# Second attention: the turn of the weights as a product with a diagonal of inverse sums

**Profile.** One profiled execution on the slowest core, in us unless ns is written; L12 is line 12 of the kernel. 1 busy time (PEld: TensorE's weight loads), 2 busy tenths in 40 slices (PEclk: granted clock), 3 DMA queues, 4 the chain that ended last, 5 costly groups with the idle time before them and its releaser, 6 DMA issues. The chain is left out here.

```text
span 328.8 us, 6602 instructions; the slowest of 8 cores (322.0 to 328.8 us)
## 1 busy us (share of the span) xinstructions
PE 302.2 (92%) x2397; PEld 142.3 (43%) x2397; DVE 252.0 (77%) x414; ACT 218.2 (66%) x391; POOL 113.0 (34%) x177
## 2 busy tenths in 40 slices
PE   6999899799999999999999998699978998989993
PEld 2434223122333323333223322255757674779982
DVE  0579969679988999889999940137999862999964
ACT  2551358579888888888888899511475772888751
POOL 2500000000100344123431440005566640599972
PEclk9999969989999999999999999959997999999999
DMA  4183204404322000000000000004900000063000
GB/s 130 28 265 113 77 19 127 109 3 144 112 86 66 5 2 4 1 2 0 2 2 1 3 0 2 3 0 119 263 2 0 3 0 1 3 191 98 2 2 16
DMA packets 19404, 16.51 MB, mean 50 GB/s; under 512 B 3064, under 2 KB 17288, under 8 KB 19272
## 3 DMA queue, kind: packets, MB, share of 16 engines
q1 hardware_dynamic: 18268, 15.63, 16.0%
q10 hardware_dynamic: 1104, 0.46, 0.6%
HBM read 12.74 MB, written 3.28 MB: 49 GB/s over the span
## 5 line engine op out<-in xcount | busy, mean ns | idle before, releaser
L437 DVE TENSOR_REDUCE neg_parts<-ps 128x2 f32<-128x1024 f32 x128 | 151.6, 1218 | 17.3 <-PE ps L566 16.9
L352 ACT ACTIVATE e_ring<-ps 128x1024 f32<-128x1024 f32 x128 | 130.5, 1026 | 35.7 <-PE ps L579 32.6
L595 PE MATMUL ps<-e_ring,v_stage 128*32 128x256 f32 x1024 | 83.7, 401 | 1.5 <-ACT e_ring L352 1.5
L566 PE MATMUL ps<-k_stack,q_stack 48*128 48x512 bf16 x256 | 50.4, 391 | 2.7 <-DMA q_stack<-qk_rows 2.3
L579 PE MATMUL ps<-q_stack,k_stack 50*128 50x512 bf16 x256 | 51.1, 396 | 1.6 <-DVE neg_parts L437 1.3
L579 PEld LDWEIGHTS ps<-q_stack,k_stack 50*128 50x128 bf16 x256 | 12.3, 93 | 56.1 <-issue 39.9
L595 PEld LDWEIGHTS ps<-e_ring,v_stage 128*32 128x32 f32 x1024 | 20.6, 109 | 35.4 <-issue 31.2
L236 POOL TENSOR_TENSOR o_sum<-o_split 128x72 f32<-128x72 f32 x15 | 4.7, 314 | 82.7 <-ACT o_split L338 82.7
L1336 POOL TENSOR_TENSOR act_lo<-act,act_hi 128x256 fp32r<-128x256 f32 x30 | 23.5, 805 | 2.2 <-ACT act_hi L1365 2.2
L517 PE MATMUL ps<-warm 128*128 128x512 bf16 x73 | 22.8, 439 | 1.2 <-DVE warm L372 1.2
L566 PEld LDWEIGHTS ps<-k_stack,q_stack 48*128 48x128 bf16 x256 | 12.4, 94 | 26.3 <-ACT e_ring L352 8.7
(11 more groups left out here) (227 smaller groups left out, 518.0 us busy)
## 6 DMA issues: line engine op xcount, KB each, us to landing
qk_rows<-parts SPq DMA_DIRECT2D x24, 128.0 KB, 1.9
w_raw<-in_L_ffn_W_up SPq DMA_DIRECT2D x6, 512.0 KB, 5.5
w_raw<-in_L_ffn_W_down SPq DMA_DIRECT2D x6, 256.0 KB, 5.8
k_stack<-qk_rows SPq DMA_DIRECT2D x14, 96.0 KB
q_stack<-qk_rows SPq DMA_DIRECT2D x14, 96.0 KB
parts<-in_L_ffn_W_up SPq DMA_DIRECT2D x4, 256.0 KB, 3.4
w_qkv<-in_L_ffn_qkv_w SPq DMA_DIRECT2D x3, 256.0 KB, 3.9
expert_sel<-in_expert_sel SPq DMA_DIRECT2D x1, 768.0 KB, 5.9
```

What stands on the lines that cost most here:

```text
L352: nc.scalar.activation(e_ring[:, i % E_RING], slot(S_ITEM[i]), ACT.Exp).then_inc(z["e_done"], 1)
L437: v.tensor_reduce(neg_parts[:].rearrange("p r t c a -> p (r t c) a")[:, at, :], slot(M_ITEM[b]), AX.X, ALU.max, negate=True).then_inc(z["m ...
L566: m = mm(slot(item)[:, a, :], q_stack[rows, pair, q0:q0 + P], k_stack[rows, pair, 512 * c:512 * c + 512], start=True, stop=True)
L595: m = mm(ps[row:row + 32, O_BANK + u % 2, at], v_stage[:, kt, 2 * (u // 2) + a, :], e_ring[:, (TILES * u + kt) % E_RING, a, at], start=(fi ...
```

**Starting point.**

| | before |
|---|---|
| median of 3 runs | 328.41 us (327.72 to 329.58) |
| profiled execution, its own time | 330.63 us |
| profiled span, slowest core (core 2) | 328.8 us |
| spans of all cores | 322.0 to 328.8 us |
| TensorE busy (all stages) | 302.2 us, 92% |
| VectorE, ScalarE, GpSimd busy | 252.0, 218.2, 113.0 us |
| the stage of the change, about | 225 to 276 us of the span |
| GpSimd's divisions (line 855), 8 | 13.9 us busy, mean 1.745 us |

**Computes.**

```python
logits = jnp.einsum('bhqd,bhkd->bhqk', q, k) / math.sqrt(DH)
...
logits = jnp.where(mask, -jnp.inf, logits)
lse = jax.nn.logsumexp(logits, axis=-1, keepdims=True)
denom_log = jnp.logaddexp(lse, attn_sink.reshape(1, H, 1, 1))
attn = jnp.exp(logits - denom_log)
y = jnp.einsum('bhqk,bhkd->bhqd', attn, v)
y = y.transpose(0, 2, 1, 3).reshape(Bx, Tx, H * DH)
x = x + (y @ proj_w + proj_b)
```

**Change tried.** GpSimd (VectorE for half of the last two groups) no longer multiplies the weights. It multiplies the identity by the inverse sums, which gives for each head a 128x128 diagonal in a new tile `scale_by`. TensorE's transposition of the raw weights by the identity becomes a product of the raw weights (the stationary side) with that diagonal (the moving side): the result is the transposed weights, each query's column multiplied by its inverse sum. Orders and semaphores stay as they are.

```diff
--- before.py
+++ after.py
@@ -819,6 +819,7 @@
         den = sb("den", [P, GROUPS, REP])
         inv = sb("inv", [P, GROUPS, REP])
         probs = sb("probs", [P, 4, REP, 2 * P])
+        scale_by = sb("scale_by", [P, 4, REP, P])
         pT = sb("pT", [P, 4, 2, REP * P])
         yT = sb("yT", [P, GROUPS // 2, REP, P])
         squares = sb("squares", [P, OWN, D])
@@ -850,9 +851,9 @@
         def _(sp):
             load_next(sp)
 
-        def divided(eng, g, lo, hi):
-            p = probs[:, g % 4, lo:hi, :]
-            return eng.tensor_tensor(p, p, inv[:, g, lo:hi].unsqueeze(2).broadcast_to([P, hi - lo, 2 * P]), ALU.mult)
+        def diagonal(eng, g, lo, hi):
+            return eng.tensor_tensor(scale_by[:, g % 4, lo:hi, :], ident[:].unsqueeze(1).broadcast_to([P, hi - lo, P]),
+                                     inv[:, g, lo:hi].unsqueeze(2).broadcast_to([P, hi - lo, P]), ALU.mult)
 
         def rotated(eng, kind, i):
 
@@ -872,7 +873,7 @@
             def divide(k):
 
                 g.wait_ge(z["inv"], k + 1)
-                divided(g, k, 0, REP if k < SHARED else REP // 2).then_inc(z["weights"], 1)
+                diagonal(g, k, 0, REP if k < SHARED else REP // 2).then_inc(z["weights"], 1)
 
             for n in range(EARLY):
                 rotate(n)
@@ -972,7 +973,7 @@
                     v.wait_ge(z["den"], g + 1)
                     invert(g)
                 v.wait_ge(z["inv"], g + 1)
-                divided(v, g, REP // 2, REP).then_inc(z["weights_dve"], 1)
+                diagonal(v, g, REP // 2, REP).then_inc(z["weights_dve"], 1)
 
             def maxima(g):
 
@@ -1094,7 +1095,7 @@
 
                         pe.wait_ge(z["rope_read"], ITEM_BANK.index(P_BANK[w]) + 1)
                     for r in range(REP):
-                        m = tr(ps[:, TURN_BANK[g][w], r * P:(r + 1) * P], probs[:, g % 4, r, w * P:(w + 1) * P], ident[:])
+                        m = mm(ps[:, TURN_BANK[g][w], r * P:(r + 1) * P], probs[:, g % 4, r, w * P:(w + 1) * P], scale_by[:, g % 4, r, :], start=True, stop=True)
                     m.then_inc(z[f"pT_ps{w}"], 1)
 
             def weighted_sums(n):
```

**Effect.** Slower: a run takes 2.5% more time than it did.

| | before | after |
|---|---|---|
| median of 4 runs | 328.79 us (327.72 to 329.58) | 337.00 us (335.42 to 338.68) |
| ratio, 95% interval | | 1.0249 [1.0167, 1.0332] |
| profiled span, slowest core | 328.8 us (core 2) | 336.2 us (core 1) |
| records of the turn on TensorE | 64 | 128 |
| GpSimd, line 855, median length | 1.894 us | 1.038 us |

Slower, by 8.2 us between the medians. The forecast was 333.7 us with a range to 336.6, so the direction was right and the time lay just outside.

A forecast was written before the change was run, and what follows sets the result against it. TensorE, busy all the time from 260 to 270 us, was taken as the bound: longer turns add 6.3 us (4.6 and 1.7), 1.0 us comes back, so 328.4 + 5.3 = 333.7 us, range 330.8 to 336.6.

The forecast's parts named there:

- A turn grows by 0.93 us: On TensorE, a group's eight transpositions (1.09 us) become eight real float32 products, priced at the output projection's 2.00 us.
- The turns of groups 3 to 7 count in full, 4.6 us: On TensorE's saturated stretch in the second half of the stage, five turns each grow by 0.93 us, 4.6 us.
- Groups 1 and 2 add 1.7 us: On TensorE, these turns stand between scores already late; with about 0.2 us idle ahead of the second, they add 1.7 us.
- 1.0 us comes back from group 0's side: At the stage's start, VectorE free 0.9 us sooner, copy-out 0.4 us sooner and less clock fall give 1.0 us back.
- Together these two steps give net +0.7 us: Groups 1 and 2 add about 1.7 us on TensorE, and 1.0 us comes back at group 0.
- The relief of the second stalled operation of VectorE is worth nothing in this kernel: The 1.25 us at 254.42 frees ScalarE only, as TensorE's own row is then the later one.
- Less idling may spare part of the clock's fall: Near group 0, less TensorE idling than 1.92 us may spare part of the clock's fall to 0.78; within the 1.0 us.
- The stage's growth is the kernel's: The experts behind the stage wait for its end, so its 5.3 us add whole to 328.4 us, giving 333.7 us.

**Why the direction and the stage's growth were right, and the time was missed.**

A turn is the transposition of one group's weights, eight tiles of 128x128; there are eight groups, 0 to 7. The main cause of the slowdown is TensorE's turn. A transposition of a 128x128 float32 tile is one record on TensorE; a real float32 product of that size is two, at the same pace. The change turned 64 of one into 64 of the other. A run with this part alone (products with the identity, the division left on GpSimd) made the stretch from the second attention's start to the end 110.7 us instead of 103.9: 6.8 us. The smaller multiplication, alone, brought it down to 102.3. The whole change has 109.2, so it costs 5.3 us; the rest of the 8.2 us between the first medians is scatter of the slowest core, as far as the runs can tell.

The steps of the prediction, one by one:

- **A turn grows by 0.93 us** (priced by the output projection, whose eight products took 2.00 us where eight transpositions took 1.09; the rows themselves differ by 0.91). Right: from the turn of group 2 to the weighted sum behind it took 0.97 us before (257.08 to 258.05) and 1.88 after (258.82 to 260.70). For the float32 transpose mode the Trainium skill, TensorE: Matmul & The Clock Gate, section Terms, states "4× faster for FP32"; in this kernel's traces the factor in time is 1.88 / 0.97 = 1.9, and the measurement decides.
- **The turns of groups 3 to 7 count in full, 4.6 us, as TensorE is always busy there.** Right: that stretch grew from 9.82 to 14.47 us, by 4.65.
- **Groups 1 and 2 add 1.7 us** (two turns, less 0.2 us of idle time ahead of the second). Too much: from the start of group 1's turn to the first weighted sum it took 5.50 us instead of 4.2 in the mean of the cores, 1.3 more. In the profile before, TensorE's row ahead of group 2's turn had been idle for 0.37 us, not 0.2, and began 0.65 us after the last score:

```profile
255.97 0.28 PE L1080 MATMUL ps_w<-kT,q_lo 128*128 128x256 f32 x1
256.62 0.63 PE L1049 MATMUL ps_w<-ident,q_rot 128*128 128x128 f32 x4 [0.37 <-DVE q_lo L954]
257.08 1.04 PE L1097 MATMUL ps_w<-ident,probs 128*128 128x128 f32 x8
```

  With the change it begins 0.12 us after it (258.26 to 258.38), so some 0.5 us of group 1's longer turn was absorbed.
- **1.0 us comes back from group 0's side: the first half of its turn is copied out 0.4 us sooner, and less of the clock's fall is paid.** The mechanism was right, and the size too large. That copy starts 23.95 us after the stage's first transposition instead of 24.35 on the cores that had kept their clock before, 0.4 sooner as forecast. Group 1's turn begins 28.25 us after it on every core, instead of 28.65 on those cores, 28.7 to 29.3 on the others, 28.9 in the mean. So 0.4 us came back without the clock and 0.2 more with it, 0.6 in all. TensorE even idles 1.18 us ahead of that turn, for VectorE's low part of the queries. The chain behind the 0.4 us: the multiplication of 512 columns on GpSimd takes 1.04 us instead of 1.89; a four-column operation of VectorE, which ends with the first of them in both traces, takes 0.87 instead of 1.73; and TensorE idles 1.06 us for the keys behind it instead of 1.92. In Trainium Architecture — The Big Picture, section What this means for kernel authors, the Trainium skill says that within the engines only the port pair that VectorE and GpSimd share contends, and that it is an exclusive lock. The trace agrees: the small operation ends with GpSimd's (1.73 and 0.87 us), and takes 0.14 us where GpSimd is idle. Not everything of VectorE is held, though: the reciprocal of one input just ahead of it, beside the same multiplication, takes 0.18 us in both traces, as it does alone.
- **Together these two steps give net +0.7 us.** Measured +0.6: the first weighted sum begins 33.75 us into the attention instead of 33.1. That this agrees is luck, as both terms were 0.4 us too large and they cancel.
- **The relief of the second stalled operation of VectorE is worth nothing in this kernel.** Right: two operations of VectorE in a row took 0.15 and 1.25 us before, and 0.36 and 0.15 with the change. With the diagonal and transpositions, from group 1's turn to the first weighted sum it took 3.71 us instead of 4.23, half a microsecond gained; with products it took 5.50 with the short multiplication and 5.51 with the long one.
- **Less idling may spare part of the clock's fall.** Right in kind, small in size. With the short multiplication (1.05 us of idle time) the stage, from its first transposition to the end of its last product, took the same on all 24 cores of three profiles, 57.4 us with products and 50.5 with transpositions; with the long one (1.9 us) it differed from core to core, from 51.9 to 52.2 us before, and with products and the long multiplication by as much as 1.3 us, where the granted clock of a five-microsecond stretch was 0.72. With the long multiplication three or four of eight cores kept their clock in each of three profiles, at the same 1.9 us, so the idle time alone doesn't decide it.
- **The stage's growth is the kernel's: 328.4 + 5.3 = 333.7 us, range 330.8 to 336.6.** This is the step that failed. The 5.3 us came out to a tenth (5.1 to 5.5 on single cores), by two equal errors as said above; the experts behind the stage passed them on whole, with 51.8 us from its last product to the end before and after.

  But the metric is the slowest of eight cores, and where that one stands is decided ahead of the change, in the first attention, by how long its granted clock falls: in one execution of the changed kernel the cores began the second attention between 217.1 and 227.0 us, the latest with a granted clock of 0.80 from 40 to 80 us and the earliest with 1.00, and every one of them took 109.1 to 109.3 us from there.

  The median of three runs of before, 328.4 us, was taken as a fixed base, though repeated runs of the very same kernel spread from 326.7 to 331.5 us, and the four of the changed kernel had slowest cores 4.2 to 6.3 us above the mean of the eight, 5.1 in the mean. The four of the kernel before have no times of single cores on record. An estimate: the time lay 1.7 to 1.9 us above the span of the slowest core wherever both are known, so their median of 328.8 us puts it at 327.0, 2.1 to 2.8 us above the mean of the cores in later executions. The difference, 2.3 to 3.0 us, is about what the 5.3 us leave of the 8.2.

  A second comparison of the same two kernels gave 1.0127 [1.0059, 1.0194], 4.2 us, where the first had given 1.0249 [1.0167, 1.0332], 8.2 us; 5.3 of 328.8 us is 1.0161, inside the one and just below the other. Between the two comparisons the median of the kernel before moved from 328.8 to 330.0 us and that of the changed one from 337.0 to 335.0. The range should have held the draw of two medians, 1 to 2 us each, beside the doubt about the sum.

That the change lengthens those early falls of the clock is not borne out: over the executions used, the slowest core stood 4.2 us above the mean with it (8 executions) and 3.9 without it (26), and the mean of the cores rose from between 324.2 and 324.9 to between 329.6 and 330.1 us. With so few executions an effect below about 1 us on the slowest core stays open, and what makes the clock fall on one core and not on another in the first attention was not tested.

**What to carry to other kernels.**

A scale folded into a transposition is free only on paper: it makes a real product of it, and in float32 that was twice the time on the engine that was already full here, to relieve one that was not. Price such a move by a row of the same shape and kind in the same trace (here the output projection), count the repetitions that stand where the engine is never idle, and that part of the sum comes out to a tenth of a microsecond (4.65 us here, for 4.6). Where the engine does go idle, read how long each row had been waiting before, since a longer neighbour is absorbed by just that. Then ask what the metric adds: for the slowest of several cores, look at how executions of the unchanged kernel spread before giving a range, and compare stretches that begin at the change, core by core, before explaining a difference of the medians.

**What the runs showed of the hardware that was not expected.**

- The half as large multiplication on GpSimd, with transpositions kept and the weights left undivided, was worth 1.6 us by itself (102.3 us against 103.9, ratio 0.9955 [0.9914, 0.9997]), with GpSimd hardly ever waited for (0.8 us in all, by TensorE's weight loads). Up to the first weighted sum 1.63 us had come back: 0.85 up to the projection that waits for the keys, 0.26 up to group 1's turn, where the clock had fallen before, and 0.52 behind it. The first goes with VectorE's operation on four columns, 1.73 us long before and 0.87 us then. The last goes with two such operations in a row, 0.15 and 1.25 us before, 0.82 and 0.15 us then: in both traces the longer of the two ends with GpSimd's rotary addition beside it (255.67 and 255.66 us before, 253.24 and 253.22 then), and GpSimd gets to that addition sooner.
- A turn met by a lowered clock is dear: with products and the long multiplication, sixteen records took 3.13 us after 1.90 us without work (granted clock 0.61 from 244.0 to 247.3 us), and 1.95 us later on the same core (1.00 from 250.3 to 252.4 us).
